# Expert blocks of a routed feed-forward taken from two lists, the first made after six of eight batches are routed

## The edit

The blocks come from two lists. The first has 40 blocks (`FIRST_NB`), all full, from the counts after batch 5; `first_blocks()` works it out on VectorE within step 6 of stage A. SyncE loads the first eight of them when the scatters of batches 0 to 5 have landed and TensorE has made its last difference products. The other 31 come from `late_blocks()`, after the last batch; only the loads of blocks from 16 on wait for the last scatters, and those from 40 on for the pads and the second list. Beside this, a batch's choice, ranks and slots are made one step behind its update instead of partly two: `best_two(n - 1)` now stands ahead of the two updates of `u` in step n, and TensorE makes `ranks(n - 1)` at the end of step n. All eight splits of weights stand in the steps or right behind them (before, four in the steps, one before the last slots and three behind the addresses). Each pair of half-width updates of `u` becomes one instruction. Some tiles move so that they outlive stage A.

```diff
@@ -105,6 +105,10 @@
     W = H + 16
     TOKEN, CHOICE = H, H + 1
     CAP = T + P
+    CUT = B - 2
+    FIRST_NB = (2 * CUT * S - E * (P - 1)) // P
+    LATE_NB = NB - FIRST_NB
+    assert FIRST_NB % 2 == 0
     NOWHERE = float(2 * 2 * T)
     R = B * TB
     QS = P // R
...
@@ -315,7 +320,6 @@
         carried = sem("carried")
         ranks_psum = sem("ranks_psum")
         slots_set = sem("slots_set")
-        totals_psum = sem("totals_psum")
         addresses_ready = sem("addresses_ready")
         pads_stored = sem("pads_stored")
         dst_ready = sem("dst_ready")
@@ -411,14 +415,13 @@
         uT_bank = [bank[4], bank[5]]
         logit_bank = [bank[6 + s][:, 0:TB * E].rearrange("p (t e) -> p t e", e=E) for s in range(2)]
         rank_bank = [bank[6 + s][:, 2 * TB * E:3 * TB * E].rearrange("p (e t) -> p e t", t=TB) for s in range(2)]
-        total_bank = bank[0][:, 0:E]
+        total_bank = [bank[6 + s][:, 3 * TB * E:3 * TB * E + E] for s in range(2)]
         W_DMAS, BIAS_DMAS, PLACE_DMAS = 2, 1, 2
         MIDDLE, FIRST, LAST, BEFORE, AFTER = range(5)
         N_CONST_A = 8
         DIFF_STEPS = 14
         N_Z = 11
         C_DMAS = 5
-        EARLY = 4
         at = lambda n: (n, n % UNROLL, n // UNROLL)
         stored = lambda s: 16 * len(range(s, NB, UNROLL))
         KIND_STEPS = 2
@@ -468,13 +471,11 @@
             sp.wait_ge(matrix_ready, 3)
             sp.dma_start(regions[E * CAP:E * CAP + P, :], pad_row[:]).then_inc(pads_stored, 16)
             sp.wait_ge(addresses_ready, 1)
-            for e in range(E):
-                at = sp.value_load(pads_at[0:1, e:e + 1], min_val=0, max_val=E * CAP - P)
-                sp.dma_start(regions[ds(at, P), :], pad_row[:]).then_inc(pads_stored, 16)
-            sp.wait_ge(addresses_ready, 2)
-            for s in range(FS):
-                sp.wait_ge(scattered[s], 16 * 2 * TB * (B // FS))
-            sp.wait_ge(pads_stored, 16 * (E + 1))
+            for n in range(CUT):
+                if n + FS >= CUT:
+                    sp.wait_ge(scattered[n % FS], 16 * 2 * TB * (n // FS + 1))
+            sp.wait_ge(pads_stored, 16)
+            sp.wait_ge(lap_ready, 2 * B)
 
             def load_rows(n):
                 row = sp.value_load(block_row[0:1, n:n + 1], min_val=0, max_val=E * CAP)
@@ -485,7 +486,14 @@
 
             for n in range(UNROLL):
                 load_rows(n)
-            sp.wait_ge(rowT_lo_ready, 1)
+            sp.wait_ge(addresses_ready, 2)
+            for e in range(E):
+                at = sp.value_load(pads_at[0:1, e:e + 1], min_val=0, max_val=E * CAP - P)
+                sp.dma_start(regions[ds(at, P), :], pad_row[:]).then_inc(pads_stored, 16)
+            for n in range(UNROLL, 2 * UNROLL):
+                load_rows(n)
+            for s in range(FS):
+                sp.wait_ge(scattered[s], 16 * 2 * TB * (B // FS))
             for dst, src in ((kind_row_i[:, 0, :], kinds.rearrange("(o b) -> o b", o=1)),
                              (k_raw[:], ffn_k.rearrange("(k p) f -> p k f", p=P)),
                              (scales[:, 0:1], in_scale.partition_broadcast(P)),
@@ -497,7 +505,11 @@
                              (v_sb[:], v.rearrange("(a o) -> a o", o=1))):
                 sp.dma_start(dst, src).then_inc(w1_loaded, 16)
 
-            for n in range(UNROLL, NB):
+            for n in range(2 * UNROLL, FIRST_NB):
+                load_rows(n)
+            sp.wait_ge(pads_stored, 16 * (E + 1))
+            sp.wait_ge(addresses_ready, 3)
+            for n in range(FIRST_NB, NB):
                 load_rows(n)
 
             for s in range(UNROLL):
@@ -824,8 +836,6 @@
                         pe.matmul(into, diff[:, SELF], half[:, s, tiles, 0:H], start=(half is x_hi), stop=False)
                         mm = pe.matmul(into, diff[:, SELF], half[:, s, tiles, 2:H + 2], start=False, stop=(half is x_lo))
                     mm.then_inc(pair_psum, 1)
-                if n >= 2:
-                    ranks(n - 2)
                 if n >= 1:
                     u_transposed(n - 1)
                 wait_count(pe, u_ready, n)
@@ -845,6 +855,7 @@
                     mm.then_inc(lap_ready, 1)
                 if n >= 1:
                     route(n - 1)
+                    ranks(n - 1)
 
             def u_transposed(n):
                 pe.wait_ge(u_ready, n + 1)
@@ -866,6 +877,8 @@
 
             def ranks(n):
                 pe.wait_ge(so_far_ready, n + 1)
+                if n == CUT - 1 or n == B - 1:
+                    pe.matmul(total_bank[n % 2], ones_b[:], so_far[:, n % 2, :, TB], start=True, stop=True)
                 pe.matmul(rank_bank[n % 2], above[:], chosen_by[:, n % 2, :, 1:TB + 1], start=True, stop=False)
                 pe.matmul(rank_bank[n % 2], ones_b[:], so_far[:, n % 2, :, 0:TB], start=False, stop=False)
                 pe.matmul(rank_bank[n % 2], ones_b[:], base_b[:], start=False, stop=True).then_inc(ranks_psum, 1)
@@ -874,11 +887,9 @@
             pe.wait_ge(matrix_ready, 3)
             pe.wait_ge(router_loaded, 16)
             straight(B, 2, step_a)
-            ranks(B - 2)
             u_transposed(B - 1)
             route(B - 1)
             ranks(B - 1)
-            pe.matmul(total_bank, ones_b[:], so_far[:, (B - 1) % 2, :, TB], start=True, stop=True).then_inc(totals_psum, 1)
 
             def rows_transposed(g):
                 for i, n in enumerate(steps[g]):
@@ -1157,27 +1168,21 @@
                 dve.tensor_tensor(u, u, X[:, ds(n * TB, TB), 0:H], ALU.mult).then_inc(flow_step, 1)
                 if n + 1 < B:
                     x_low(n + 1)
-                if n >= 2:
-                    slots_of(n - 2)
+                if n >= 1:
+                    split(n - 1)
+                    best_two(n - 1)
                 dve.wait_ge(pair_psum, 2 * n + 2)
-                dve.wait_ge(flow_step, 2 * n + 1)
-                for g in range(2):
-                    ug = u[:, 2 * g:2 * g + 2, :]
-                    op = dve.scalar_tensor_tensor(out=ug, in0=pair[g][:].rearrange("p (t h) -> p t h", h=H),
-                                                  scalar=zs[:, ZX, ds(n)], in1=ug, op0=ALU.mult, op1=ALU.add)
-                    op.then_inc(flow_step if g == 0 else pair_read, 1)
-                dve.wait_ge(flow_step, 2 * n + 2)
+                dve.wait_ge(flow_step, n + 1)
+                dve.scalar_tensor_tensor(out=u, in0=gu_banks[:, 2:4].rearrange("p g (t h) -> p (g t) h", h=H),
+                                         scalar=zs[:, ZX, ds(n)], in1=u, op0=ALU.mult, op1=ALU.add).then_inc(pair_read, 1)
+                if n >= 1:
+                    slots_of(n - 1)
                 dve.wait_ge(pair_read, n + 1)
                 dve.wait_ge(lap_ready, 2 * n + 2)
-                for g in range(2):
-                    ug = u[:, 2 * g:2 * g + 2, :]
-                    op = dve.scalar_tensor_tensor(out=ug, in0=lap[g][:].rearrange("p (t h) -> p t h", h=H),
-                                                  scalar=zs[:, ZY, ds(n)], in1=ug, op0=ALU.mult, op1=ALU.add)
-                op.then_inc(u_ready, 1)
-                if n >= 1:
-                    best_two(n - 1)
-                if n < EARLY:
-                    split(n)
+                dve.scalar_tensor_tensor(out=u, in0=gu_banks[:, 0:2].rearrange("p g (t h) -> p (g t) h", h=H),
+                                         scalar=zs[:, ZY, ds(n)], in1=u, op0=ALU.mult, op1=ALU.add).then_inc(u_ready, 1)
+                if n == CUT:
+                    first_blocks()
 
             def split(e):
                 dve.wait_ge(hi_ready, e + 1)
@@ -1229,39 +1234,63 @@
                 then(dve.tensor_reduce(slots_f[:], placed[:], AX.X, ALU.add))
                 dve.tensor_copy(slots[:, n], slots_f[:]).then_inc(slots_set, 1)
 
+            COUNT, PADDED, END, ONE, JUMP, FULL, TAKEN, AT, ROOM, BIG = range(10)
+            ends_of = lambda i: ends[:, i, :]
+
+            def rounded_down(plus, into):
+                then(dve.tensor_scalar(ends_i[:, 0, :], ends_of(COUNT), float(plus), None, ALU.add))
+                then(dve.tensor_scalar(ends_i[:, 1, :], ends_i[:, 0, :], 7, 7, ALU.logical_shift_right,
+                                       ALU.logical_shift_left))
+                then(dve.tensor_copy(ends_of(into), ends_i[:, 1, :]))
+
+            def blocks_from(first, count):
+                own = slice(first, first + count)
+                then(dve.tensor_tensor_scan(ends_of(END), ends_of(ONE), ends_of(PADDED), 0.0, ALU.mult, ALU.add))
+                then(dve.tensor_tensor(blk_past[:, 0:count], blk_f[:, 0:count].unsqueeze(2).broadcast_to([P, count, E]),
+                                       ends_of(END).unsqueeze(1).broadcast_to([P, count, E]), ALU.is_ge))
+                then(dve.tensor_reduce(blk_at[:, 0:count], blk_past[:, 0:count], AX.X, ALU.add))
+                then(dve.tensor_scalar(block_is[:, own], blk_at[:, 0:count], float(E - 1), None, ALU.min))
```

(73 more changed lines are left out.)

## The program it belongs to

```python
du_dt = zX[:, :, None] * lap_x + zY[:, :, None] * lap_y + zR[:, :, None] * y * (1.0 - y)
...
logits = x @ router_weight
top_vals, top_idx = jax.lax.top_k(logits, K)
scores = jax.nn.softmax(top_vals, axis=-1)
w = jnp.zeros((T, E), x.dtype).at[jnp.arange(T)[:, None], top_idx].set(scores)
gu = jnp.einsum('th,ehf->tef', x, gate_up_proj) + gate_up_proj_bias
...
act = (up + 1.0) * glu
down = jnp.einsum('tei,eih->teh', act, down_proj) + down_proj_bias
out = jnp.einsum('te,teh->th', w, down)
...
x = x + _L0_ffn_ref(_L0_cond_ref(x, ...), ...)
x = x + _L1_ffn_ref(_L1_cond_ref(x, ...), ...)
```

## Baseline

| | |
|---|---|
| median of 3 (lowest to highest) | 505.06 us (501.69 to 505.6) |
| the profiled execution: time, span | 505.6 us, 503.9 us |
| mean granted TensorE clock | 0.865 |
| busy in the span: PE, DVE, ACT, POOL | 367.0, 342.5, 212.2, 169.2 us |
| stage A and the setting up of the blocks | 0 to about 150 us |
| stage B | about 150 to 363 us |
| stage C | about 363 to 504 us |

### Profiler output for the unedited kernel

How to read it: one execution, slowest core, us unless ns; L and a number is a source line. 1 busy time by engine, 2 the same in 40 slices (tenths; PEclk the granted TensorE clock), 3 DMA queues, 4 the chain that set the end, 5 groups by cost and what they waited for, 6 DMA issues and landing times.

```text
span 503.9 us, 8309 instructions
## 1 busy us (share of the span) xinstructions
PE 367.0 (73%) x2221; PEld 307.0 (61%) x2221; DVE 342.5 (68%) x838; ACT 212.2 (42%) x364; POOL 169.2 (34%) x188
## 2 busy tenths in 40 slices
PE   1975570924007999999989999999438858888872
PEld 1855560824005888877778788888324537777761
DVE  6796672704914878877778778887389943587882
ACT  4642431300002443433334344444236544699972
POOL 4027374563840335433333333333510007012121
PEclk9999595865557999999999999999859985699975
DMA  6969122131333332332222323211099600023535
GB/s 219 363 223 332 57 101 77 66 112 44 133 123 98 106 114 83 115 99 84 86 85 88 93 89 102 93 50 64 17 385 360 212 2 0 1 36 49 85 49 118
DMA packets 41325, 58.13 MB, mean 115 GB/s; under 512 B 6462, under 2 KB 30914, under 8 KB 41154
## 3 DMA queue, kind: packets, MB, share of 16 engines
q1 hardware_dynamic: 31106, 36.62, 22.9%
q0 software_dynamic: 10176, 20.98, 13.7%
HBM read 31.15 MB, written 27.34 MB: 116 GB/s over the span
## 4 chain that ended last, share of the span: by engine, by line
PE 33%; DVE 21%; issue 17%; another core or an unknown queue 6%; ACT 6%; POOL 5%; DVEq 3%; DMA 1%; SPq 0%; POOLq 0%; ACTq 0%
PE gu_banks L898 13%; PE bank L898 7%; POOL regions L561 4%; DVE gu_sum L1286 3%; PE bank L926 2%; DVEq L1284 2%; PE bank L889 2%; DVE lift L1507 2%; PE bank L935 2%; ACT rowT_hi L662 2%; DVE act L1303 2%; DVE actT_lo L1309 1%; DVE flow L1174 1%; ACT scaled L760 1%
## 5 line engine op out<-in xcount | busy, mean ns | idle before, releaser
L581 POOL DMA_INDIRECT y_rows<-outs,slot_dst x71 | 70.0, 986 | 145.0 <-ACT outs L680 131.7
L561 POOL DMA_INDIRECT regions<-flow,slots x64 | 68.4, 1069 | 68.1 <-DVE slots L1230 49.8
L898 PE MATMUL gu_banks<-gu_hi,rowT_hi 128*128 x142 | 59.7, 420 | 1.8 <-DVE rowT_lo L1274 1.6
L898 PE MATMUL gu_banks<-gu_lo,rowT_hi 128*128 x142 | 56.5, 398 | 0.0
L898 PE MATMUL gu_banks<-gu_hi,rowT_lo 128*128 x142 | 56.4, 397 | 0.0
L1286 DVE TENSOR_TENSOR gu_sum<-gu_banks,gu_bias 128x512 f32<-128x512 f32 x71 | 48.3, 687 | 10.6 <-DVE counts L1352 0.8
L1274 DVE TENSOR_TENSOR rowT_lo<-bank,rowT_hi 128x512 fp32r<-128x512 f32 (+1 forms) x37 | 24.8, 670 | 42.1 <-ACT rowT_hi L662 42.1
L667 ACT ACTIVATE gelu<-gate 128x512 f32<-128x512 f32 (+1 forms) x37 | 22.8, 615 | 51.2 <-DVE gate L1294 46.7
L898 PE MATMUL bank<-dn_hi,actT_hi 128*128 x142 | 40.2, 283 | 0.0
L898 PE MATMUL bank<-dn_lo,actT_hi 128*128 x142 | 40.1, 282 | 0.0
L898 PE MATMUL bank<-dn_hi,actT_lo 128*128 x142 | 39.9, 281 | 0.0
(11 more groups left out here) (295 smaller groups left out, 1028.6 us busy)
## 6 DMA issues: line engine op xcount, KB each, us to landing
rows<-regions SPq DMA_DIRECT2D x71, 136.0 KB
picks<-y_rows SPq DMA_DIRECT2D x16, 512.0 KB, 7.3
X<-in_x SPq DMA_DIRECT2D x8, 512.0 KB, 7.8
gu_lo<-in_L_ffn_gate_up_proj SPq DMA_DIRECT2D x8, 512.0 KB, 8.0
out<-X SPq DMA_DIRECT2D x7, 512.0 KB, 7.1
out<-ffn_sum POOLq DMA_DIRECT2D x7, 512.0 KB, 5.6
dn_lo<-in_L_ffn_down_proj SPq DMA_DIRECT2D x8, 256.0 KB, 8.4
gu_bias<-_L_ffn_gate_up_proj_bias SPq DMA_DIRECT2D x1, 2048.0 KB
```

Source lines behind the costliest of these rows:

```text
L561: pool.indirect_dma_start(out=regions, out_offset=bass.IndirectOffsetOnAxis(ap=slots[:, n, c, t:t + 1], axis=0), in_=flow[:, n % FS, t, :] ...
L581: pool.indirect_dma_start(out=y_rows, out_offset=bass.IndirectOffsetOnAxis(ap=slot_dst[:, m:m + 1], axis=0), in_=outs[:, m % UNROLL, :], i ...
L898: mm = pe.matmul(acc, left[:, cols], right[:, ds(expert), part, :].rearrange("p e f -> p (e f)"), start=(not begun and part == 0 and left ...
```

## A guess before measuring

Stage B was taken as bound by TensorE, so only its start could move. The terms -16 + 2.5 + 5 + 17 - 15 = -6.5 us led to a forecast of 498.5 us, range 489 to 510.

## On the chip

The kernel now needs 3.1% less time.

| | before | after |
|---|---|---|
| median (lowest to highest), 12 runs each | 503.8 us (495.52 to 506.48) | 484.55 us (481.89 to 488.0) |
| ratio to before, 95% interval | | 0.9685 (0.9632 to 0.9739) |
| profiled execution, span | 503.9 us | 481.6 us |
| first low half of stage B on VectorE | 152.47 us | 134.19 us |
| last store to `y_rows` issued | 361.2 us | 343.7 us |

By the ratio the change is worth about 16 us (13 to 19), by the two medians 19.25 us. Of the 22.3 us between the two spans, 17.5 stand at the last store of stage B. The other 4.8 us lie in stage C, which the change doesn't touch, and go with a lower granted clock in the execution profiled before (0.79 for 0.86 over the same 603 matmuls), so they are put down to the clock and not to the change.

The account below looks back on a forecast made before the run.

Parts of the forecast that it names:

- The gain if the last slots stayed where they were: Start of stage B: with last slots still at 129.73, the first low half starts near 136.5, a gain of 16 us.
- The price of the new steps: Stage A: first list 2.5 us, three more splits 5, wait for logits about 17 over seven steps; 24.5 in all.
- the size of the stalls that go: VectorE in stage A: about 15 of 29 us of unexplained idle time to go, as scatter bursts become single.
- gain at the scatters: Start of stage B: first blocks wait for VectorE's program instead of scatters, a gain of 16 us with last slots unmoved.
- the last scatter's time: End of stage A, kernel before: last scatter issued at 143.88 us, landing 2.43 us later, setting stage B's start.

## Looking back

### Why the prediction was wrong

**Cause of the gain.** Stage B starts 18.3 us earlier (the first low half, VectorE's first work on a block, is at 134.19 us for 152.47). Two things make that. With the lists kept but all loads made to wait for the last scatter, the first low half was at 146.02 us and the kernel took 496.46 us. With the lists kept and the old order of stage A put back, it was at 147.70 us and 496.58 us (there the three splits of weights behind the second list, which TensorE waits for, also cost an estimated 5.3 us). Before, VectorE's program (last slots at 129.7 us) and the last scatter (landed at 146.3 us) were both late. The early loads take the scatters out of the path, and the new order frees VectorE from most of the time for which they held it up. A third run agrees: in the kernel before with a pause between batches, VectorE's last slots came 19.3 us earlier, at 110.29 us, and the first low half only 3.5 us earlier, since the scatters stayed in the path.

**What was right.** The prediction said that before the change the last scatters set the start of stage B and that afterwards VectorE's own program would. That holds: after the change ScalarE begins its first rounding at 133.50 us, 0.04 us after VectorE's token weights, for which it waits. The gain if the last slots stayed where they were was put at 16 us; from last slots to first low half the two kernels differ by 14.7 us (22.7 and 8.1). The price of the new steps (first list, more splits, the wait for logits) was put at 24.5 us. From the first update of `u` to the last, stage A took 96.5 us before and 96.6 us after (19.36 to 115.87, 19.29 to 115.89). With the unexplained waits of 31.7 and 3.3 us taken off, that is 64.8 and 93.3 us. So the price was 28.5 us by subtraction, near it.

**The step that failed: the size of the stalls that go.** The prediction let 15 of about 29 us of VectorE's unexplained idle time disappear, since the scatters would come in runs of eight instead of sixteen. The link to the scatters was right and the size was not: 28.4 of 31.7 us went (a fourth wait, of 2.7 us, had not been counted). Runs of eight are not half as bad as runs of sixteen. They cost VectorE 3.3 us in this execution, and 10.6 us (about 7.5 of it with its inputs there) in one of the kernel whose loads were made to wait, which has the same stage A; by that one, too, 21.1 us went and not 15. A second term was missing altogether: the tail between the last update of `u` and the last slots fell from 13.9 to 10.2 us. TensorE makes the last transposes right behind the update (at 115.95 us for 118.52), no longer behind the ranks of the batch before, and the split that stood ahead of the last slots now falls into the wait for the logits.

The start of stage B was forecast 6.5 us earlier and came 18.3 us earlier. The 11.8 us between them are, within 0.1 us, 13.4 more stall gone and 3.6 less tail, against 4.0 more price and 1.3 less gain at the scatters. The forecast of 498.5 us was 14 us too high; the other 2.2 us are the median before (503.8 us in the comparison, 505.06 in the forecast) and the spread of the runs.

**What shows that the scatters cause the waits.** Their pattern was changed in both directions. With a pause between batches added to the kernel before, no unexplained wait over a microsecond was left, out of 31.7 us, and the kernel took 499.0 us, a ratio of 0.9911 (0.9872 to 0.9949). With the scatters of the kernel after held back so that two batches went out on end, it took 500.81 us for 484.55; VectorE had 11.8 us of unexplained waits in stage A and 3.6 us in the first steps of stage B, and ScalarE 5.3 us there. That edit also held buffers longer, so not all of the 16 us is the runs' doing. With the old order put back under the two lists, the runs of sixteen came back and with them 36.3 us of waits; that kernel took 496.58 us. With the choice put behind the updates, the steps were about 2 us shorter, but the first two batches went out on end, a wait of 8.4 us stood beside them, and the kernel took 489.22 us. The length of a run alone doesn't settle it: in the kernel after, the first two batches went out with 1.63 us between them and no unexplained wait, while with 1.1 us between them, in the kernel whose loads were made to wait, one of 7.4 us stood there, about 4.3 of it with the logits done.

**The long scatter.** The prediction took the last scatter's time as given. Three times a scatter took 5.0 to 6.0 us instead of 0.96: in the kernel before (5.02), with the pause added to it (5.62), and with the old order under the two lists (6.04). Each time it began beside three splits of weights on end on VectorE and ended 0.86 to 0.87 us after the last of them, so VectorE seems to hold up GpSimd there. In the kernel before that put the last scatter 4.1 us later. By these times about 4 of the 6.5 us that the new order is worth by itself come from where the splits stand, and not from the runs; no run moved the splits alone.

**What stays open.** How a run of scatters holds up VectorE and ScalarE was not tried. The profile shows no semaphore and no busy engine. VectorE did other work inside the same runs, so it isn't shut out for the whole of one. Two waits in the kernel before (to 84.99 and 114.46 us), two with the old order under the lists (57.54, 88.75) and one with the choice behind the updates (53.46) all ended 2.4 to 2.5 us after the issue of the run's last scatter was over. The very last scatter landed 2.43 us after its issue began. If the others did too, these waits ended about 1 us after the landing, an estimate. Others ended inside a run (52.81 and 73.73 us before). That points to something of the engines' that queues behind the scatters' DMAs, but it is not shown. The supply of instructions would be a candidate: the Trainium skill, "Runtime: NRT & Kernel Launch", section "Instruction fetch mechanics", says that each engine's sequencer fetches its next page of instructions with a DMA queue of its own, and that this is mostly hidden. The page of this profile lists two queues of kind "instruction" with 43 packets in all. Three of the four long waits before hold no packet of theirs and the longest holds one, between 106 and 107 us, over 7 us before it ended; between 84 and 86 us no DMA queue moved a packet. So the records don't bear the candidate out, and no run here tests it.

### What to carry to other kernels

A chain of small dependent steps that runs beside a long, unbroken run of indirect DMAs may be held up for a good part of it. Look at when its unexplained waits end, and if that is just behind the end of a run, break the run up, even with an added wait. A reordering that looks like a loss by its own step time can pay in the engine that it paces. Look the other way too, at whether a row of large VectorE operations stretches a scatter that others wait for. And when two things end late side by side (here VectorE's list and the last scatter), price both changes together: in the traces, one of each, they moved the start by 4.8 and 6.5 us alone and by 18.3 together, though the measured ratios show no more than the sum.

### What the runs showed of the hardware

- One added wait of GpSimd, for the landing of the batch ahead, made a kernel faster (499.0 us, ratio 0.9911, 0.9872 to 0.9949).
- During a run of sixteen scatters, VectorE stood idle up to 13.04 us with its inputs, as far as the profile shows them, long there. With runs of eight the longest such wait up to the last update of `u` was 3.3 us in one execution and 7.4 us in another (4.3 of it with the logits done).
- Not only VectorE: ScalarE waited for 5.3 us without a cause in the profile when a run of sixteen lay over the first steps of stage B.
- An indirect scatter is issued every 1.27 us (0.96 us busy and 0.30 us between), and the last one landed 2.43 us after its issue began.
- Beside three splits of weights on end on VectorE (float32 subtractions of 128x1024 and 128x512, 5.3 us in all), one scatter took 5.02, 5.62 and 6.04 us in three kernels and ended 0.86 to 0.87 us after the last split.
